# A graph network's kernel: layer 0's two tables in tiles of their own, and the scans of the destination logits inside layer 3's edge phase

## Chip, cores and metric

One core of a Trainium2 chip runs the whole program. The metric is its device time in microseconds, as the median of several runs. Times inside the kernel come from one profiled execution.

## What is computed

A graph with 12,500 nodes of 128 features and 200,000 edges sorted by destination passes four layers. Each starts with a layer norm and a relu and adds its result to the node features. Layer 0 is an attention over edges with a leaky relu, layer 1 a plain sum of messages by source, layer 2 a continuous filter on edge distances, layer 3 an attention with four heads. The change touches layers 0 and 3. Cut to them:

```
# layer 0
feat_src = (x @ W_src + b_src).reshape(N, H, D)
feat_dst = (x @ W_dst + b_dst).reshape(N, H, D)
e = feat_src[s_idx] + feat_dst[d_idx]        # then leaky relu, score, softmax over d_idx
# layer 3
Wh = (h @ W.T).reshape(N, H, D)
attn = (concat([Wh[src], Wh[dst]], -1) * a[None]).sum(-1)
attn = leaky_relu(attn, 0.2) + edge_feat @ W_e.T
# softmax of attn over the edges of a destination, weighted sum of Wh[src]
```

The term of `attn` that comes from `Wh[dst]` has four numbers per node (one per head), kept in the table `ar_tab`. Every edge of a destination needs the same four.

## The kernel before

Edges are padded to 200,704 and laid out with 1568 consecutive edges on each of 128 partitions (`S` = 1568). Nodes are padded to 12,544, 98 per partition (`NT`), in 14 groups of 7 (`NG`, `GT`). The program is a row of phases. Each has its own tiles, semaphores and five instruction streams, and ends with a clearing of its semaphores and a barrier of all engines, so a phase starts when the slowest engine of the one before it has ended. The order is: front, edge phase 0, seam, node phase 0-1, scatter phase of layer 1, node phase 1-2, edge phase 2, seam, node phase 2-3, fill, edge phase 3, seam, last node phase.

**Front phase.** For each group of nodes, VectorE norms, TensorE transposes and multiplies, and VectorE's `table(g)` writes the two tables of layer 0 into one tile of 264 columns per node: columns 0 to 131 are the source's features and logits, 132 to 263 the destination's (L393 to L401). SyncE stores the two halves to `tab0s` and `tab0d` in DRAM (L252, L253). In DRAM the 7 nodes of a group lie one after another on each partition's stretch, 132 numbers each. ScalarE, beside its own work, issues two `clear` transfers per group (1848 KB each, zeros into `spread`), and 28 more at the start of edge phase 0. Ahead of the barrier SyncE waits until all table stores have landed, and VectorE's last instruction computes `cut` (L495). In edge phase 0 GpSimd issues 56 gathers, then waits until all clears have landed (`k.cleared`) before it scatters into `spread`.

**The destination's logits of layer 3.** Node phase 2-3 writes `tab3` and `ar_tab` and scatters each node's four logits to `starts`, at the row of its first edge; all other rows of `starts` are zero. The fill phase loads `starts` into `z` (L1749), gathers for each partition the logits of its first destination into column 0 (L1755), and one scan per head (L1761) carries each value on to the following edges of the same destination, by `keep`, which is 0 where a new destination begins. The result is the tile `AR` with heads outermost:

```
v.tensor_tensor_scan(out=k.AR[:, h, :], data0=k.keep[:, 0:S], data1=z[:, :, h], ...)
```

**Edge phase 3.** It takes 56 chunks of 28 edges per partition, 4 buffers deep, 4 chunks a turn. SyncE loads indices (`load_idx`, L1068) and edge features (`load_chunk`, L1076). GpSimd gathers rows of `tab3`, one indirect DMA per edge column, 28 per chunk (L1150), and may start on a buffer when its former chunk is stored. TensorE multiplies the edge features (L1373). VectorE adds row and `AR` (L1214), does the softmax's running maximum with short scans (L1223, L1228), scales the rows (L1238), and sums along the edges with 28 chained instructions (L1263). Edge phase 0 is built alike; its corresponding sum is L1208, which reads from a tile with 132 numbers per edge.

Of the kernel before, what the change touches and what calls it, by code (L numbers as in the profile page):

```python
# [17 lines left out]
P = 128  # L18
HEADS, HDIM = 4, 32
D = HEADS * HDIM  # L20
JC = 28
# [44 lines left out]
def bc_mid(ap, n):  # L66

    return ap.unsqueeze(1).to_broadcast([ap.shape[0], n, ap.shape[1]])
# [48 lines left out]
def front_phase(nc, k, a):  # L117
# [4 lines left out]
    S, NT, NG = k.S, k.NT, k.NG  # L122
    BN, BW = a["dst_blocks"].shape
    KB = BN // P
    TW = 264
    pieces = [(0, 2), (2, 5), (5, 9), (9, NG)]
    with Phase(nc, "front") as ph:
        N3 = [P, GT, D]
# [1 line left out]
        cen, sq = ph.sb("cen", N3), ph.sb("sq", N3)  # L130
        h = [ph.sb(f"h{q}", N3) for q in range(2)]
        hT, rT = ph.sb("hT", [P, GT * P]), ph.sb("rT", [P, GT * P])
        tab = [ph.sb(f"tab{q}", [P, GT, TW]) for q in range(3)]
        fine = [ph.sb(f"fine{q}", [P, GT + 1, BW], I32) for q in range(2)]
        sign = ph.sb("sign", [P, GT + 1, BW], BF)
        below = ph.sb("below", [P, KB, GT * P], BF)
# [67 lines left out]
        def group(g):  # L204
            return slice(g * GT, (g + 1) * GT)
# [5 lines left out]
        @block.sync  # L211
        def _(sp):
            ph.give_credits(sp)
            sp.dma_start(coarse_i[:, :], a["dst_coarse_T"]).then_inc(coarse_in, 16)

            def load_x(n):
                lo, hi = pieces[n][0] * GT, pieces[n][1] * GT
                sp.dma_start(k.X[:, lo:hi, :], x_v[:, lo:hi, :]).then_inc(x_in[n], 16)

            load_x(0)  # L220
            with nc.allow_non_contiguous_dma(reason="the attention vectors and biases as columns"):
                sp.wait_ge(attn_zero, 1)
                for hd in range(HEADS):
                    sp.dma_start(k.attn_cols[hd * HDIM:(hd + 1) * HDIM, hd:hd + 1], a["L0_gnn_attn"][hd:hd + 1, :].rearrange("o c -> c o")).then_inc(attn_in, 16)
                for out, in_ in weights:
                    sp.dma_start(out, in_).then_inc(w_in, 16)
            load_x(1)
            sp.dma_start(dst_i, a["dst"]).then_inc(dst_in, 16)
            sp.dma_start(lastd_i[:, :], a["dst_last"].to_broadcast([P, P])).then_inc(dst_in, 16)
            load_x(2)  # L230
            load_x(3)
            with nc.allow_non_contiguous_dma(reason="a bias column"):
                for out, in_ in loads:
                    sp.dma_start(out, in_).then_inc(dma_in, 16)
            sp.wait_ge(dve_step, 1)
            with nc.allow_non_contiguous_dma(reason="the attention vectors as columns"):
                for hd in range(HEADS):
                    for half in range(2):
                        sp.dma_start(acol[hd * HDIM:(hd + 1) * HDIM, half * 4 + hd:half * 4 + hd + 1],
                                     a["L3_gnn_a"][hd:hd + 1, half * HDIM:(half + 1) * HDIM]  # L240
                                     .rearrange("o c -> c o")).then_inc(acol_in, 16)
            sp.wait_ge(zero_ready, 1)
            sp.dma_start(k.rows0[k.EP:k.EP + 1, :], zrow[0:1, 0:136]).then_inc(zero_out, 16)
            sp.dma_start(k.rows2[k.EP:k.EP + 1, :], zrow[0:1, 0:128]).then_inc(zero_out, 16)
            for g in range(NG):
                q = g % 3
                if g == NG - 2:
                    sp.wait_ge(src_split, 2)
                    for n, t in enumerate((src_hi, src_lo)):
                        sp.dma_start(k.src_parts[n:n + 1, :].rearrange("o (p s) -> (o p) s", s=S), t[:, :]).then_inc(src_out, 16)  # L250
                sp.wait_ge(tab_ready, g + 1)
                sp.dma_start(k.tab0s.rearrange("(p t) c -> p t c", t=NT)[:, group(g), :], tab[q][:, :, 0:132]).then_inc(tab_out[q], 16)  # L252
                sp.dma_start(k.tab0d.rearrange("(p t) c -> p t c", t=NT)[:, group(g), :], tab[q][:, :, 132:264]).then_inc(tab_out[q], 16)  # L253
                if g == 6:
                    sp.wait_ge(misc_free, 1)
                    sp.dma_start(dist[:, :], a["edge_weight"]).then_inc(cut_in, 16)
                    sp.dma_start(src_i, a["src_T"].rearrange("o (p s) -> (o p) s", s=S)).then_inc(src_in, 16)
            sp.wait_ge(src_out, 32)
            sp.wait_ge(zero_out, 32)
            for q in range(3):  # L260
                sp.wait_ge(tab_out[q], len(range(q, NG, 3)) * 32)
# [30 lines left out]
        def _(v):  # L292
# [91 lines left out]

            def table(g):
                q = g % 2
                tb = tab[g % 3]
                pc = psC[:, 0:GT * 256].rearrange("p (t c) -> p t c", c=256)
                sc = psS[:, q * 84:q * 84 + 84].rearrange("p (t c) -> p t c", c=12)
                v.wait_ge(tab_ps, g + 1)  # L390
                if g >= 3:
                    v.wait_ge(tab_out[g % 3], g // 3 * 32)
                ch.step(v.tensor_tensor(tb[:, :, 0:D], pc[:, :, 0:D], bc_mid(k.b0[:, 0:D], GT), ALU.add))  # L393
                ch.step(v.tensor_tensor(tb[:, :, 132:260], pc[:, :, D:2 * D], bc_mid(k.b0[:, D:2 * D], GT), ALU.add))
                v.wait_ge(self_ps, g + 1)
                ch.step(v.tensor_tensor(tb[:, :, 128:132], sc[:, :, 0:4], bc_mid(bsc[:, 0:4], GT), ALU.add))
                if g == 10:
                    ch.step(v.tensor_copy(k.seam[:, :], psS[:, 256:256 + P]))
                    ch.step(v.tensor_copy(k.w3[:, D:D + 8], psS[:, 400:408]))
                ch.step(v.tensor_tensor(k.sself[:, group(g), :], sc[:, :, 8:12], bc_mid(bsc[:, 8:12], GT), ALU.add))  # L400
                v.tensor_tensor(tb[:, :, 260:264], sc[:, :, 4:8], bc_mid(bsc[:, 4:8], GT), ALU.add).then_inc(tab_ready, 1)  # L401

            def edges():

# [591 lines left out]
def edge_phase(nc, k, a, layer):  # L996
# [12 lines left out]
    with Phase(nc, f"e{layer}") as ph:  # L1009
# [27 lines left out]
            eT_ready, r_ready, r_used = ph.sem("eT_ready"), ph.sem("r_ready", credit=4), ph.sem("r_used", credit=4)  # L1037
        if layer == 3:
            floor = ph.sb("floor", [P, HEADS, JC])
            eft = [ph.sb(f"eft{z}", [16, JC * P]) for z in range(2)]  # L1040
            attr_in = [ph.sem(f"attr_in{z}") for z in range(2)]
        if layer == 2:
# [21 lines left out]
        def _(sp):  # L1064
# [18 lines left out]

            for q in range(BUFS):
                load_idx(q, bass.ds(q * JC, JC))
            if layer == 0:

                def load_arg(n):
# [48 lines left out]

        @block.gpsimd
        def _(pool):
            if layer == 0:  # L1140
                pool.indirect_dma_start(fcarry[:, :], None, k.tab0d, bass.IndirectOffsetOnAxis(ap=k.first_dst[:, 0:1], axis=0)).then_inc(first_in, 16)

# [24 lines left out]
        def _(v):  # L1167
# [14 lines left out]
            if layer == 0:  # L1182
# [3 lines left out]
                ch.link(v.tensor_scalar(fcarry[:, :], fcarry[:, :], k.cont[:, 0:1], None, ALU.mult))  # L1186
                fill(0, 0, 0)

            def chunk(i, q, final):
                at = i * (BUFS * JC) + q * JC  # L1190
                c1 = i * BUFS + (q + 1)
# [19 lines left out]
                    top = sc  # L1211
                if layer == 3:

                    ch.link(v.tensor_tensor(sc[:, :, :], rq[:, :, 128:132].rearrange("p j h -> p h j"), k.AR[:, :, bass.ds(at, JC)], ALU.add))  # L1214
                    ch.link(v.scalar_tensor_tensor(out=sc[:, :, :], in0=sc[:, :, :], scalar=0.2, in1=sc[:, :, :], op0=ALU.mult, op1=ALU.max))
                    v.tensor_tensor(sc[:, :, :], sc[:, :, :], scv, ALU.add).then_inc(scp_used[z], 1)
                    v.wait_ge(scp_used[z], i * (BUFS // 2) + (q // 2 + 2))
                    ch.link(v.tensor_scalar(floor[:, :, :], sc[:, :, :], -1e9, None, ALU.max))
                    top = floor
# [516 lines left out]
            v.tensor_tensor(row[:, D:132], row[:, D:132], dg[:, 1, 0:HEADS], ALU.add).then_inc(fixed, 1)  # L1736


def fill_phase(nc, k):

    S = k.S
    with Phase(nc, "fill") as ph:
        z = ph.sb("z", [P, S, HEADS])
        z_in, first_in, filled = ph.sem("z_in"), ph.sem("first_in"), ph.sem("filled")
        block = ph.block()

        @block.sync
        def _(sp):
            sp.dma_start(z[:, :, :], k.starts[0:k.EP, :].rearrange("(p s) c -> p s c", s=S)).then_inc(z_in, 16)  # L1749

        @block.gpsimd
        def _(pool):

            pool.wait_ge(z_in, 16)
            pool.indirect_dma_start(z[:, 0, :], None, k.ar_tab, bass.IndirectOffsetOnAxis(ap=k.first_dst[:, 0:1], axis=0)).then_inc(first_in, 16)  # L1755

        @block.vector
        def _(v):
            v.wait_ge(first_in, 16)
            for h in range(HEADS):  # L1760
                v.tensor_tensor_scan(out=k.AR[:, h, :], data0=k.keep[:, 0:S], data1=z[:, :, h], initial=0.0,  # L1761
                                     op0=ALU.mult, op1=ALU.add).then_inc(filled, 1)


def gnn_program(nc, a):
    k = Ctx()
    k.EP = a["dst"].shape[0] * a["dst"].shape[1]
# [22 lines left out]
    with ExitStack() as st:  # L1790
# [38 lines left out]
        edge_phase(nc, k, a, 2)  # L1829
        seam_phase(nc, k, a, 2)  # L1830
        node_phase(nc, k, a, 2, 3)
        k.AR = sb("AR", [P, HEADS, k.S])
        fill_phase(nc, k)
        edge_phase(nc, k, a, 3)
        seam_phase(nc, k, a, 3)
        node_phase(nc, k, a, 3, None)
# [60 lines left out]
```

## Time and profile before

| | |
|---|---|
| median of 3 runs | 10593.32 us (10591.97 to 10603.13) |
| profiled execution | 10592.27 us |
| its span, first to last instruction | 10590.5 us |
| busy, VectorE / GpSimd | 5837.5 us (55%) / 7724.7 us (73%) |
| busy, TensorE multiply / load | 5462.8 us (52%) / 4452.5 us (42%) |
| mean DMA rate | 130 GB/s |

Busy shares are averages over phases with different limits, so each phase has to be read by itself. PE is TensorE's multiply and PEld its weight load, DVE is VectorE, ACT ScalarE, POOL GpSimd and SP SyncE; a q behind the name means its sequencer or an instruction that issues a DMA. "Idle before" names what ended the wait ahead of an instruction; "issue" stands for time in which the engine waited for nothing that the profile shows.

### The profile page before, as it was taken

The page shows a single profiled execution, that of the slowest core. Times are in us where ns is not written, and L with a number is a line of the kernel's source. Part 1 is how long each engine was busy: PE and PEld are TensorE (multiplying, and loading weights), DVE is VectorE, ACT ScalarE, POOL GpSimd, SP SyncE. Part 2 cuts the span into 40 slices and gives each one's busy share as a digit, 9 for nine tenths or more (in the row PEclk, how much of TensorE's full clock was granted, in tenths as well). Part 3 has the DMA queues.
Part 4 walks back from the last instruction along what each step waited for, and adds up shares of the span by engine and source line. Part 5 has one row for each costly group of instructions (what it writes and reads, how often), then busy time and mean ns, then how long its engine had stood idle before and what let it go on. Part 6 is the DMA issues. An engine that isn't in the chain of part 4 may idle for free. (4 is left out here: it accounts for less than half of the span.)

```text
span 10590.5 us, 101671 instructions
## 1 busy us (share of the span) xinstructions
PE 5462.8 (52%) x26343; PEld 4452.5 (42%) x26343; DVE 5837.5 (55%) x14765; ACT 2253.2 (21%) x4309; POOL 7724.7 (73%) x6982
## 2 busy tenths in 40 slices
PE   6066656563475555555552278676775433333330
PEld 5066556563364444444441244343443333333330
DVE  8078777776564444444441745454544355555555
ACT  3011111111343333333331133333322200000003
POOL 3477777775688888888888077777776677777775
PEclk7577777776555555555555555656656655555555
DMA  9655555553365555555554533434343244444442
GB/s 320 270 191 204 189 189 189 190 189 107 106 110 88 88 87 88 86 89 87 84 87 45 194 120 124 127 125 126 122 129 88 65 113 120 113 119 113 119 113 84
DMA packets 600010, 1376.49 MB, mean 130 GB/s; under 512 B 172405, under 2 KB 429274, under 8 KB 548418
## 3 DMA queue, kind: packets, MB, share of 16 engines
q0 software_dynamic: 400176, 461.91, 24.5%
q1 hardware_dynamic: 191418, 805.43, 21.5%
q10 hardware_dynamic: 8064, 105.98, 2.4%
q14 instruction: 316, 2.59, 0.1%
q8 instruction: 36, 0.59, 0.0%
HBM read 737.57 MB, written 635.23 MB: 130 GB/s over the span
## 5 line engine op out<-in xcount | busy, mean ns | idle before, releaser
L1150 POOL DMA_INDIRECT e_row<-tab,e_sidx x3136 | 2988.0, 953 | 1226.8 <-issue 955.2
L1501 POOL DMA_INDIRECT by_src<-e_sums,e_to x1568 | 2494.3, 1591 | 532.4 <-issue 377.4
L1150 POOL DMA_INDIRECT e_row<-tab0s,e_sidx x1568 | 1507.6, 961 | 486.5 <-issue 477.6
L1263 DVE SCALAR_TENSOR_TENSOR e_row<-e_row,e_kb 128x132 f32<-128x132 f32 (+1 forms) x4536 | 1621.2, 357 | 162.3
L1632 PE MATMUL e_sps<-e_f,e_same 128*128 128x128 f32 x3136 | 762.5, 424 | 1141.9 <-issue 1081.6
L1373 PE MATMUL e_scp<-wet,e_eft 16*128 16x4 f32 x3136 | 677.5, 349 | 1290.0 <-DMA e_eft<-in_edge_attr_T 1290.0
L1347 PE MATMUL e_eT<-ident,e_row 128*128 128x128 f32 x3136 | 707.7, 311 | 1045.1 <-DMA e_row<-tab0s,e_sidx 645.8
L1373 PEld LDWEIGHTS e_scp<-wet,e_eft 16*128 16x128 f32 x3136 | 672.8, 327 | 1294.9 <-issue 684.8
L1632 PEld LDWEIGHTS e_sps<-e_f,e_same 128*128 128x128 f32 x3136 | 698.7, 327 | 1183.9 <-issue 1107.6
L985 DVE SCALAR_TENSOR_TENSOR e_f<-e_f,e_kb 128x132 f32<-128x132 f32 x3024 | 1079.4, 357 | 107.9
L1347 PEld LDWEIGHTS e_eT<-ident,e_row 128*128 128x128 f32 x3136 | 547.0, 218 | 1048.8 <-issue 994.8
L1544 DVE TENSOR_TENSOR e_dup<-e_same,before 128x512 f32<-128x512 f32 x392 | 269.5, 688 | 1185.1 <-ACT e_same L1584 1182.4
L1617 PE MATMUL e_vps<-we,e_attr 65*128 65x128 f32 x3136 | 797.2, 434 | 0.0
L1617 PEld LDWEIGHTS e_vps<-we,e_attr 65*128 65x128 f32 x3136 | 683.5, 321 | 167.3 <-issue 107.8
L1581 ACT ACTIVATE e_same<-e_bps,e_scol 128x128 f32<-128x128 f32 x1568 | 446.5, 368 | 1374.8 <-POOLq L1500 1127.6
L1400 PE MATMUL e_wps<-fw,e_u 128*128 128x128 f32 x3136 | 704.5, 395 | 0.0
L1348 PE MATMUL e_eT<-ident,e_f 128*128 128x128 f32 x3136 | 670.9, 299 | 0.0
L1400 PEld LDWEIGHTS e_wps<-fw,e_u 128*128 128x128 f32 x3136 | 602.9, 287 | 146.5 <-issue 146.5
L1383 PE MATMUL e_zps<-e_rbf,fw 51*128 51x512 f32 x784 | 587.9, 881 | 28.7 <-ACT e_rbf L1289 28.7
L1300 ACT ACTIVATE e_rT<-e_eT 128x512 f32<-128x512 f32 x392 | 234.0, 597 | 1478.4 <-PE e_eT L1348 1466.1
L1348 PEld LDWEIGHTS e_eT<-ident,e_f 128*128 128x128 f32 x3136 | 542.3, 216 | 0.0
L1318 ACT ACTIVATE e_u<-e_zps 128x512 f32<-128x512 f32 x392 | 232.6, 595 | 1326.6 <-PE e_zps L1383 1326.0
(303 smaller groups left out, 7496.4 us busy)
## 6 DMA issues: line engine op xcount, KB each, us to landing
rows<-e_row SPq DMA_DIRECT2D x112, 1904.0 KB
e_f<-spread SPq DMA_DIRECT2D x112, 1848.0 KB, 7.6
spread<-zero_rows ACTq DMA_DIRECT2D x56, 1848.0 KB
rows<-e_row SPq DMA_DIRECT2D x56, 1792.0 KB
e_attr<-in_edge_attr_T SPq DMA_DIRECT2D x56, 896.0 KB, 11.2
e_row<-tab,e_sidx POOLq DMA_INDIRECT x3136
by_src<-zero_rows SPq DMA_DIRECT2D x98, 480.0 KB
n_part<-by_src SPq DMA_DIRECT2D x98, 448.0 KB, 6.1
```

The costliest lines, as they stand in the source:

```text
L985: self.ch.link(self.v.scalar_tensor_tensor(out=self.F[:, j, :], in0=prev, scalar=self.kb[:, j:j + 1], in1=self.F[:, j, :], op0=ALU.mult, o ...
L1150: pool.indirect_dma_start(R[q][:, j, 0:GC], None, table, bass.IndirectOffsetOnAxis(ap=sidx[q][:, j:j + 1], axis=0)).then_inc(rows_in[q], 16)
L1263: ch.link(v.scalar_tensor_tensor(out=rq[:, j, 0:SUM], in0=prev, scalar=kb[q][:, j:j + 1], in1=rq[:, j, 0:SUM], op0=ALU.mult, op1=ALU.add))
L1347: pe.matmul(o, R[q][:, 4 * b + j, 0:D], k.ident[:, :], start=True, stop=False)
L1348: mm = pe.matmul(o, F[z][:, 4 * b + j, 0:D], k.ident[:, :], start=False, stop=True)
L1373: mm = pe.matmul(scp[z][:, j * HEADS:(j + 1) * HEADS], eft[z][:, j * P:(j + 1) * P], k.wet[:, :], start=True, stop=True)
L1383: pe.matmul(ring(zps, q * NB + b), k.fw1[lo:lo + 51, :], rbf[q % 2][lo:lo + 51, at:at + 512], start=True, stop=True).then_inc(z_ready, 1)
L1400: mm = pe.matmul(ring(wps, q * NB + b, j), u[:, (4 * b + j) * P:(4 * b + j + 1) * P], k.fw2[:, :], start=False, stop=(j == 3))
L1501: pool.indirect_dma_start(k.by_src[j % SUMS], bass.IndirectOffsetOnAxis(ap=to[q][:, j:j + 1], axis=0), sums[q][:, j, :], None, compute_op= ...
L1581: a1 = act.activation(same[z][:, j, :], bps[z][:, j * P:(j + 1) * P], ACT.Square, bias=scol[:, 4 * b + j:4 * b + j + 1], scale=-1.0)
L1617: mm = pe.matmul(vps[z][:, j * P:(j + 1) * P], attr[w][0:65, (4 * b + j) * P:(4 * b + j + 1) * P], k.we[0:65, :], start=True, stop=True)
L1632: mm = pe.matmul(sps[z][:, j * D:(j + 1) * D], same[z][:, j, :], F[w][:, 4 * b + j, 0:D], start=True, stop=True)
```

## The change

The 264-column tile becomes two tiles of 132 columns, `tabs` and `tabd`, three of each. VectorE writes the same five pieces to them, and the two stores read each tile whole. The fill phase is deleted. Edge phase 3 has a tile `AR` of its own, now with the head innermost. SyncE loads `starts` straight into it, behind the four index loads and ahead of the edge features. GpSimd gathers the first destinations' logits into the small tile `first` ahead of its other gathers. VectorE copies `first` into column 0 and does the four scans in place, ahead of chunk 0. The sum with `AR` reads it with the axes swapped.

```diff
-        tab = [ph.sb(f"tab{q}", [P, GT, TW]) for q in range(3)]
+        tabs, tabd = ([ph.sb(f"{x}{q}", [P, GT, 132]) for q in range(3)] for x in ("tabs", "tabd"))
...
-                sp.dma_start(k.tab0s.rearrange("(p t) c -> p t c", t=NT)[:, group(g), :], tab[q][:, :, 0:132]).then_inc(tab_out[q], 16)
-                sp.dma_start(k.tab0d.rearrange("(p t) c -> p t c", t=NT)[:, group(g), :], tab[q][:, :, 132:264]).then_inc(tab_out[q], 16)
+                sp.dma_start(k.tab0s.rearrange("(p t) c -> p t c", t=NT)[:, group(g), :], tabs[q][:, :, :]).then_inc(tab_out[q], 16)
+                sp.dma_start(k.tab0d.rearrange("(p t) c -> p t c", t=NT)[:, group(g), :], tabd[q][:, :, :]).then_inc(tab_out[q], 16)
...
-                ch.step(v.tensor_tensor(tb[:, :, 132:260], pc[:, :, D:2 * D], bc_mid(k.b0[:, D:2 * D], GT), ALU.add))
+                ch.step(v.tensor_tensor(td[:, :, 0:D], pc[:, :, D:2 * D], bc_mid(k.b0[:, D:2 * D], GT), ALU.add))
...
+            AR, first = ph.sb("AR", [P, S, HEADS]), ph.sb("first", [P, HEADS])
+            ar_in, first_in, ar_filled = ph.sem("ar_in"), ph.sem("first_in"), ph.sem("ar_filled")
...
             for q in range(BUFS):
                 load_idx(q, bass.ds(q * JC, JC))
+            if layer == 3:
+                sp.dma_start(AR[:, :, :], k.starts[0:k.EP, :].rearrange("(p s) c -> p s c", s=S)).then_inc(ar_in, 16)
...
         def _(pool):
+            if layer == 3:
+                pool.indirect_dma_start(first[:, :], None, k.ar_tab, bass.IndirectOffsetOnAxis(ap=k.first_dst[:, 0:1], axis=0)).then_inc(first_in, 16)
...
+            if layer == 3:
+                v.wait_ge(ar_in, 16)
+                v.wait_ge(first_in, 16)
+                ch.link(v.tensor_copy(AR[:, 0, :], first[:, :]))
+                for h in range(HEADS):
+                    v.tensor_tensor_scan(out=AR[:, :, h], data0=k.keep[:, 0:S], data1=AR[:, :, h], initial=0.0,
+                                         op0=ALU.mult, op1=ALU.add).then_inc(ar_filled, 1)
+                v.wait_ge(ar_filled, HEADS)
...
-                    ch.link(v.tensor_tensor(sc[:, :, :], rq[:, :, 128:132].rearrange("p j h -> p h j"), k.AR[:, :, bass.ds(at, JC)], ALU.add))
+                    ch.link(v.tensor_tensor(sc[:, :, :], rq[:, :, 128:132].rearrange("p j h -> p h j"), AR[:, bass.ds(at, JC), :].rearrange("p j h -> p h j"), ALU.add))
...
-def fill_phase(nc, k):
...
-        k.AR = sb("AR", [P, HEADS, k.S])
-        fill_phase(nc, k)
```

## Rows read from the trace of the kernel before

**Rows 1.** Windows: stretch and length in us, busy time per engine, granted clock, DMA share, GB/s.
```profile
0.00:277.50 277.50, 185.60 (x1545) 152.28 (x1545) 227.76 (x411) 81.86 (x159) 103.53 (x113) 0.75 0.94 315
277.50:427.00 149.50, 0.00 (x0) 0.00 (x0) 0.70 (x4) 1.28 (x1) 53.77 (x57) 0.50 0.99 412
8406.00:10401.00 1995.00, 677.52 (x3136) 672.83 (x3136) 1009.98 (x2801) 49.70 (x181) 1494.03 (x1568) 0.50 0.41 114
```
**Rows 2.** Timeline, first scatter of edge phase 0: start, us, engine, instruction, [idle before].
```profile
427.21 1.00 POOL L1161 DMA_INDIRECT spread<-e_f,start_row  x1 [69.60 <-DMA spread<-zero_rows]
```
**Rows 3.** Groups of GpSimd's gathers: 8409 to 8444, 8446 to 10380, layer 0.
```profile
L1150 POOL DMA_INDIRECT e_row<-tab,e_sidx x29 | 27.4, 944 | 27.0 <-DMA e_sidx<-in_src 18.4 <-issue 8.5
...
L1150 POOL DMA_INDIRECT e_row<-tab,e_sidx x1538 | 1465.7, 953 | 468.7 <-issue 468.7
...
L1150 POOL DMA_INDIRECT e_row<-tab0s,e_sidx x1489 | 1432.5, 962 | 453.8 <-issue 453.8
```
**Rows 4.** Timeline, 8360 to 8460: the fill phase and layer 3's start.
```profile
8378.86 0.34 SPq L1749 DMA_DIRECT2D fill_z<-starts  x1
8389.34 0.98 POOL L1755 DMA_INDIRECT fill_z<-ar_tab,first_dst  x1 [18.45 <-DMA fill_z<-starts]
8391.74 13.37 DVE L1761 TENSOR_TENSOR_SCAN AR<-keep,fill_z 128x1568 f32<-128x1568 f32 x4 [37.01 <-DMA fill_z<-ar_tab,first_dst]
...
8406.16 1.77 SPq L1068 DMA_DIRECT2D e_sidx<-in_src  x4
...
8408.76 0.96 POOL L1150 DMA_INDIRECT e_row<-tab,e_sidx  x1 [18.44 <-DMA e_sidx<-in_src]
...
8412.57 24.05 PE L1373 MATMUL e_scp<-wet,e_eft 16*128 16x4 f32 x112 [51.49 <-DMA e_eft<-in_edge_attr_T]
...
8445.19 0.35 DVE L1214 TENSOR_TENSOR e_sc<-e_row,AR 128x112 f32<-128x112 f32 x1 [38.36 <-DMA e_row<-tab,e_sidx]
```
**Rows 5.** SyncE's barrier instructions, 8360 to 8410: count, duration ns, first and last start.
```profile
L91 SPq EVENT_SEMAPHORE  x2: 17/17/17, 8378.8 to 8405.7; - x2
```
**Rows 6.** Edge phase 0's sum of logits: duration ns min/median/max, first and last start.
```profile
L1208 DVE TENSOR_TENSOR e_sc<-e_row,e_f x56: 356/358/423, 591.6 to 2489.0; 128x112 f32<-128x112 f32 x56
```
**Rows 7.** Timeline: gathers beside VectorE, in edge phase 3 and the last node phase.
```profile
9925.94 0.78 DVE L1223 TENSOR_TENSOR_SCAN e_run<-e_ng,last,e_floor 128x28 f32<-128x28 f32 x4
9926.51 1.00 POOL L1150 DMA_INDIRECT e_row<-tab,e_sidx  x1 [0.30 <-issue]
...
10479.31 1.08 DVE L826 TENSOR_TENSOR n3None_scaled<-n3None_scaled,lns 128x896 f32<-128x896 f32 x1
...
10479.43 1.77 POOL L694 DMA_INDIRECT n3None_rg<-rows,end_row  x1 [0.30 <-issue]
...
10481.44 1.08 DVE L788 TENSOR_REDUCE n3None_s<-n3None_sq 128x7 f32<-128x896 f32 x1
10481.51 0.94 POOL L694 DMA_INDIRECT n3None_rg<-rows,end_row  x1 [0.30 <-issue]
```
**Rows 8.** SyncE's own waits, 240 to 280 and 6040 to 6100: total, times, longest us.
```profile
SPq L261 <- DMA tab0d<-front_tab: 8.3, 1, 8.3
...
SPq L684 <- DMA tab<-n_tab: 2.1, 1, 2.1
```
**Rows 9.** Timeline, the front phase's last store and last compute instruction.
```profile
267.06 0.86 SPq L253 DMA_DIRECT2D tab0d<-front_tab  x1
...
271.90 1.79 DVE L495 SCALAR_TENSOR_TENSOR cut<-front_misc 128x1568 f32<-128x1568 f32 x1
```
**Rows 10.** Engines draining at the front phase's end, 262 to 280.
```profile
L87 DVEq DRAIN  x1: 17/17/17, 273.9 to 273.9; - x1
L87 SPq DRAIN  x1: 7/7/7, 276.6 to 276.6; - x1
```
**Rows 11.** DMA, 271 to 272, then SyncE's queue in 6094 to 6098.
```profile
DMA packets 334, 0.17 MB, mean 173 GB/s; under 512 B 6, under 2 KB 334, under 8 KB 334
...
q1 hardware_dynamic: 144, 0.46, 28.7%
```

More of the change, by code:

```diff
@@ L124, in front_phase @@
     KB = BN // P
-    TW = 264
     pieces = [(0, 2), (2, 5), (5, 9), (9, NG)]
@@ L386, in table @@
                 q = g % 2
-                tb = tab[g % 3]
+                ts, td = tabs[g % 3], tabd[g % 3]
                 pc = psC[:, 0:GT * 256].rearrange("p (t c) -> p t c", c=256)
@@ L392, in table @@
                     v.wait_ge(tab_out[g % 3], g // 3 * 32)
-                ch.step(v.tensor_tensor(tb[:, :, 0:D], pc[:, :, 0:D], bc_mid(k.b0[:, 0:D], GT), ALU.add))
-                ch.step(v.tensor_tensor(tb[:, :, 132:260], pc[:, :, D:2 * D], bc_mid(k.b0[:, D:2 * D], GT), ALU.add))
+                ch.step(v.tensor_tensor(ts[:, :, 0:D], pc[:, :, 0:D], bc_mid(k.b0[:, 0:D], GT), ALU.add))
+                ch.step(v.tensor_tensor(td[:, :, 0:D], pc[:, :, D:2 * D], bc_mid(k.b0[:, D:2 * D], GT), ALU.add))
                 v.wait_ge(self_ps, g + 1)
-                ch.step(v.tensor_tensor(tb[:, :, 128:132], sc[:, :, 0:4], bc_mid(bsc[:, 0:4], GT), ALU.add))
+                ch.step(v.tensor_tensor(ts[:, :, 128:132], sc[:, :, 0:4], bc_mid(bsc[:, 0:4], GT), ALU.add))
                 if g == 10:
@@ L400, in table @@
                 ch.step(v.tensor_tensor(k.sself[:, group(g), :], sc[:, :, 8:12], bc_mid(bsc[:, 8:12], GT), ALU.add))
-                v.tensor_tensor(tb[:, :, 260:264], sc[:, :, 4:8], bc_mid(bsc[:, 4:8], GT), ALU.add).then_inc(tab_ready, 1)
+                v.tensor_tensor(td[:, :, 128:132], sc[:, :, 4:8], bc_mid(bsc[:, 4:8], GT), ALU.add).then_inc(tab_ready, 1)
             def edges():
@@ L1736, in _ @@
             v.tensor_tensor(row[:, D:132], row[:, D:132], dg[:, 1, 0:HEADS], ALU.add).then_inc(fixed, 1)
-def fill_phase(nc, k):
[L1741 to L1762, printed above, removed]
 def gnn_program(nc, a):
```

## The prediction

> **What bounds the kernel.** I read the page first for the stages, then a table of windows with one row per stage, then the timeline at the two places that the diff touches. The changed code runs in three stretches [rows 1]. In the front phase (0 to 277.5 us) VectorE is busy 228 us and the DMA engines 94% of the time. In the next 149.5 us all compute engines stand still while the DMA engines are 99% busy with the clears, and GpSimd goes on only when the last clear is down, after an idle time of 69.60 us [rows 2]. In layer 3's edge phase GpSimd issues 1568 gathers one behind another. From the second chunk on it waits for nothing but issue: (1465.7 + 468.7)/1538 = 1.26 us per gather, 1.25 while VectorE idles [rows 3]. VectorE is busy half of that stage and waits for rows. So there GpSimd sets the end, and a microsecond that its first gather moves is a microsecond of the kernel; so is each one that its gathers lose.
>
> **The fill phase goes.** Its timeline [rows 4]: the load of 3136 KB is issued at 8378.86, GpSimd is released at 8389.34, the four scans run from 8391.74 to 8405.11, and SyncE's first index load of layer 3 follows at 8406.16. Between the barrier ahead of the fill phase and the one behind it lie 8405.7 - 8378.8 = 26.9 us [rows 5]. All of it is serial and on the path. Removed: **-26.9**. Barrier, semaphore clearing and phase exit are in it; the new semaphores only lengthen lists that are cleared anyway (0).
>
> **What layer 3's phase gains in work, queue by queue.** The old opening took 8408.76 - 8405.7 = 3.1 us from barrier to first gather, waiting for the index load [rows 4, 5]. Counted from the new barrier at 8378.8:
> - GpSimd: the one gather of `first`, 0.98 + 0.30 us [rows 4], is issued as early as SyncE's first load, 0.5 us behind the barrier, and over by 1.8 us, inside the 3.1 us wait. Cost 0; without that cover 1.3.
> - SyncE: the AR load stands behind the four index loads, so the first index load is not delayed. It starts at 8406.16 + 1.77 - 26.9 = 8381.0, needs the fill's 10.4 us (8378.86 to 8389.3) and perhaps 2 us more beside the gathers, so lands near 8393. The two loads of edge features queue behind it; TensorE's 24.05 us for two chunks [rows 4] then start near 8394, the first chunk's half being over near 8406.
> - VectorE: copy and scans, 0.2 + 13.4 us, end near 8407. The first chunk's rows come at 8445.19 - 26.9 = 8418.3. Scans and TensorE's products are both 11 us early, so they wait on nobody's time; VectorE stood idle 38.36 us there [rows 4].
> - The scans now write in place with a step of four elements. The old ones already read so. No row shows a scan writing so; bounds: no change, or twice as long (13.4 more; rival 3 prices it). I take no change, as the sum with AR, next below, hardly feels a step.
> - The sum with AR now reads it at a step of four. Layer 0 has that sum with a step of 132 elements at 0.36 us against 0.35 [rows 4, 6]: at most 0.01 us in each of 56 chunks, hidden except in the last. 0.
>
> **What the moved scans do to the gathers.** This is the term that is easily missed: in the fill phase GpSimd had nothing to do; now it gathers meanwhile. The last node phase shows it [rows 7]. The gather that starts at 10479.43, while the two-input L826 (both inputs in SBUF, until 10480.39) runs, takes 1.77 us and ends 0.81 us behind that instruction; the one at 10481.51, beside the one-input reduction L788, takes 0.94. A gather is held until the running two-input instruction has ended, and then takes its usual rest. Small scans do it as well: beside the last of four 28-element scans the gather took 1.00. The moved scans have two SBUF inputs (`keep`, `AR`) and last 3.34 us from one start to the next. A gather that starts in a scan ends 0.8 us behind it, the next starts at 1.1 us, inside the following scan, and is held again. So four gathers pass in the 13.4 us. From the first held start, at x (0 to 1.25 us) into the first scan, to the first free start lie 13.4 + 1.1 - x; four gathers would have taken 5.0. Loss 9.5 - x, middle **+8.9**, nothing of it recovered since GpSimd never idles later. Bounds: 0 if such scans do not hold, 12.7 if one gather waits for all four (13.4 + 1.1 - 0.6 - 1.25, rounded up). Rows at hand stand with one gather per scan: L827, the next two-input instruction, followed L826 without a gap and did not keep the gather. The Trainium skill ("SBUF — State Buffer", Who interferes with whom) says that a VectorE instruction with two SBUF inputs contends with a GpSimd instruction that reads SBUF, and that the shared ports are held for a whole instruction; the trace agrees, 1.77 against 0.94 us.
>
> **The two table tiles.** VectorE's five writes per group keep shape and count. Each store to `tab0s` or `tab0d` now reads 3696 contiguous bytes per partition instead of seven pieces of 528, as they already lie in DRAM. That matters only where somebody waits for a store, and in the front phase only SyncE's last wait does: 8.3 us, for `tab0d` [rows 8]. The last store was issued at 267.06 and VectorE's last instruction ended at 273.69 [rows 9], but SyncE drained at 276.6, against VectorE's 273.9 [rows 10]. Contiguous: the 448 KB store of the phase before layer 2 moves as 144 packets in 28.7% of 4 us, 1.15 us [rows 11], and is waited for only 2.1 us [rows 8]. Two such stores behind the last clear (near 269) land before 273. Then VectorE's `cut` ends the phase: 276.6 - 273.9 = **-2.7**, passed on in full, as the clears start at that barrier and end the next stretch. The waits of that phase list no other for a store, so nothing more comes of the freed DMA time. Bounds: 0 and 2.7.
>
> By the Trainium skill's page "DMA: Bandwidth & Descriptors" (Specifications), 512 bytes are enough for line rate, so pieces of 528 would gain nothing by merging; that is a rival below. The trace leans against it: 334 packets fill the engines for 1 us at 173 GB/s [rows 11].
>
> **Sum** against the profiled execution, 10592.27: -26.9 - 2.7 + 8.9 = -20.7, 10571.6. The median shown lies 1.05 higher: **10572.6 us**. Measurement of this kernel can tell about 0.2%, 21.2 us, from no change; my sum is 0.5 us short of that line, so the two verdicts are near even.
>
> **Rivals.**
> 1. The scans hold no gathers. For it: beside the small ones only 0.06 us shows, against 0.83 beside L826. -26.9 - 2.7 = -29.6, 10563.7. Chance 0.14.
> 2. The merged stores land no sooner, or something else ends the front phase: -26.9 + 8.9 = -18.0, 10575.3. For it: 528 bytes is no tiny piece. Against: [rows 8, 11]. 0.10.
> 3. The scans in place last twice as long. Still one gather passes per scan, so the whole 13.4 us are lost to GpSimd, and VectorE, 2 us late for chunk 0, catches up: -20.7 + 13.4 = -7.3, 10586.0. Against it: [rows 4, 6], a step cost 0.01 us in 0.35. 0.08.
> 4. Slower: the gathers of layer 3 are held more often throughout, since the instruction that reads AR and all behind it fall otherwise against them. They average 953 ns beside VectorE's work, 944 where it idles, 962 in layer 0 [rows 3]. A loss of 21.2 over before needs (20.7 + 21.2)/1568 = 27 ns more per gather, three times the step to layer 0's mean; the time is then over 10614.5. 0.04.
> The forecast has 0.62, the remaining 0.02 I give to a larger gain.
>
> **From these to the numbers.** The forecast's own spread is x (0.6 either way) and the pattern of held gathers, 9 ns x 1568 = 14 us if it vanished and as much if it became layer 0's; I take a third, 5. Of its 0.62 that puts 0.28 beyond 21.2 us of gain and 0.34 within. Faster: 0.28 + 0.14 + 0.02 = 0.44, rounded up to 0.46 for medians that scatter. Same: 0.34 + 0.10 + 0.08 = 0.52, less 0.02. Slower: 0.04. Range: from rival 1 less 4 us, 10560, two thirds of the way to rival 3, 10583, which takes in a late index load and the 12.7 us of the hold; outside remain rivals 3 and 4 and tails.
>
> **What would show it.** No fill phase, and 3.1 us from barrier to first gather of layer 3. In the first 30 gathers four held ones beside the scans, of about 3 us (3.34 - 1.1 + 0.8), the rest 0.94; without them rival 1 is right. The front phase ends 2.7 us earlier, SyncE no longer the last to drain; stores as 144 packets. Mean gather behind the scans 953. The forecast fails if the scans take another time, if the gathers' mean moves by more than 3 ns, or if the index load comes late.

## The result and the profile after

The changed kernel takes 10578.51 us (median of 20 runs, 10575.14 to 10584.91), beside 10596.01 us for the kernel before in the same comparison. The ratio is 0.9982, with a 95% interval of 0.9975 to 0.9989: 17.5 us less. The interval leaves out 1, so the gain is real, but it stays inside the 0.2% (21.2 us) up to which the prediction counts a kernel as unchanged. The time is 5.9 us above the forecast of 10572.6; 2.7 of these come from the kernel before, whose median here is 10596.01 and not 10593.32. The profiled execution took 10584.11 us, its span is 10582.3.

Windows of the stages that answer to [rows 1] (same columns):

```profile
0.00:276.20 276.20, 185.09 (x1545) 152.00 (x1545) 227.52 (x411) 81.88 (x159) 101.96 (x113) 0.75 0.83 316
...
8386.00:10391.00 2005.00, 677.49 (x3136) 672.81 (x3136) 1022.34 (x2804) 49.74 (x181) 1503.48 (x1569) 0.50 0.42 115
```

In the front phase the DMA engines are busy for less of the time (share 0.94 to 0.83) at the same rate of 315 and 316 GB/s, but the phase is only 1.3 us shorter. In layer 3's stage GpSimd is busy 9.4 us longer, with one gather more.

The timeline of layer 3's start, the answer to [rows 4]:

```profile
8388.64 1.77 SPq L1069 DMA_DIRECT2D e_sidx<-in_src  x4
8388.96 0.98 POOL L1144 DMA_INDIRECT e_first<-ar_tab,first_dst  x1 [8.66 <-POOLq L91]
8390.45 0.43 SPq L1088 DMA_DIRECT2D e_AR<-starts  x1
8403.05 0.17 DVE L1197 COPY e_AR<-e_first 128x4 f32<-128x4 f32 x1 [14.37 <-DMA e_AR<-starts]
8403.25 13.38 DVE L1199 TENSOR_TENSOR_SCAN e_AR<-keep,e_AR 128x1568 f32<-128x1568 f32 x4
8436.68 0.36 DVE L1228 TENSOR_TENSOR e_sc<-e_row,e_AR 128x112 f32<-128x112 f32 x1 [19.29 <-DMA e_row<-tab,e_sidx]
```

GpSimd alone in the same stretch, beside the scans of 8403.25 to 8416.63:

```profile
8403.81 3.62 POOL L1155 DMA_INDIRECT e_row<-tab,e_sidx  x1 [0.30 <-issue]
8407.74 3.00 POOL L1155 DMA_INDIRECT e_row<-tab,e_sidx  x1 [0.30 <-issue]
8411.05 3.02 POOL L1155 DMA_INDIRECT e_row<-tab,e_sidx  x1 [0.30 <-issue]
8414.37 3.01 POOL L1155 DMA_INDIRECT e_row<-tab,e_sidx  x1 [0.30 <-issue]
8417.68 0.94 POOL L1155 DMA_INDIRECT e_row<-tab,e_sidx  x1 [0.30 <-issue]
```

The four of 3.0 to 3.6 us stand between gathers of 0.94. From the first held start to the next free start lie 8417.68 - 8403.81 = 13.87 us; four gathers take 5.0, so 8.87 us are lost. The gap in [rows 4] before the sum with AR, 38.36 us, is now 19.29: the scans used it, and end 20 us before the rows are there.

The two barrier ends and the gathers behind them, the answers to [rows 5] and [rows 3]; first SyncE's barrier instruction ahead of the stage, then the group from 8418 to 10380, then the last gather:

```profile
L91 SPq EVENT_SEMAPHORE  x1: 17/17/17, 8388.2 to 8388.2; - x1
```
```profile
L1155 POOL DMA_INDIRECT e_row<-tab,e_sidx x1554 | 1480.4, 953 | 473.6 <-issue 473.6
```
```profile
10370.43 0.94 POOL L1155 DMA_INDIRECT e_row<-tab,e_sidx  x1 [0.30 <-issue]
```
The last gather of the kernel before:
```profile
10379.38 0.94 POOL L1150 DMA_INDIRECT e_row<-tab,e_sidx  x1 [0.30 <-issue]
```

Barrier to first gather is 8391.31 - 8388.2 = 3.1 us (8391.31 is the group's first start), as before, and the mean behind the scans is 953 ns, as before.

**The account of the two profiled executions** (10592.27 and 10584.11, 8.2 us apart). Each term is the difference of a start in one and in the other:
- the first scatter, which waits for the clears: 427.21 to 426.20, -1.0
- from there to the barrier ahead of layer 3's part: 8378.8 to 8388.2, which with the 1.0 is +10.4 in stages that the change doesn't touch
- barrier to first gather: 29.96 to 3.1, -26.9
- the gathers of layer 3, first to last start: 1970.6 to 1979.1, +8.5 (8.87 lost beside the scans, 0.4 less elsewhere)
- the rest: +0.8.

The +10.4 is put down to scatter between executions and not to the change. Most of it, 8.0, lies between the last gather of edge phase 2 and the barrier behind node phase 2-3: 307.4 us in the profile of before, 315.4 in that of after. In the ten profiles of this study it was between 307.4 and 317.0. The longest belongs to `tables_only`, whose code there is that of before, so two executions of the same stage differ by 9.6 us. Its two rows, the last gather of edge phase 2 and the load behind the barrier:

```profile
8070.81 0.95 POOL L1149 DMA_INDIRECT e_row<-tab,e_sidx  x1 [0.30 <-issue]
...
8387.86 0.35 SPq L1748 DMA_DIRECT2D fill_z<-starts  x1
```

So a term of 2 or 3 us has to be read from the stage where it arises; the difference of two spans can't show it.

### The profile page after: what moved, and what is told of

The parts are those of the page before. It is cut to its first block and busy times, and to the rows that moved or that the text cites. A ratio compares the mean times of both kernels' runs of the same rounds, so it can differ in the third digit from the quotient of the medians.

```text
span 10582.3 us, 101649 instructions
## 1 busy us (share of the span) xinstructions
PE 5423.3 (51%) x26343; PEld 4435.6 (42%) x26343; DVE 5840.1 (55%) x14766; ACT 2253.7 (21%) x4309; POOL 7735.6 (73%) x6982
## 3 DMA queue, kind: packets, MB, share of 16 engines
q1 hardware_dynamic: 169914, 805.43, 21.2%
## 5 line engine op out<-in xcount | busy, mean ns | idle before, releaser
L1414 PE MATMUL e_wps<-fw,e_u 128*128 128x128 f32 x3136 | 681.3, 385 | 0.0
L1397 PE MATMUL e_zps<-e_rbf,fw 51*128 51x512 f32 x784 | 563.5, 848 | 27.9 <-ACT e_rbf L1303 27.9
L1317 ACT ACTIVATE e_wx<-e_df 128x112 f32<-128x112 f32 x112 | 30.0, 268 | 2282.1 <-DVE e_df L1248 2282.1
```

The costliest lines, as they stand in the source:

```text
L1397: pe.matmul(ring(zps, q * NB + b), k.fw1[lo:lo + 51, :], rbf[q % 2][lo:lo + 51, at:at + 512], start=True, stop=True).then_inc(z_ready, 1)
L1414: mm = pe.matmul(ring(wps, q * NB + b, j), u[:, (4 * b + j) * P:(4 * b + j + 1) * P], k.fw2[:, :], start=False, stop=(j == 3))
```

## Experiments

All ratios are to the kernel before, measured on the same chip between the same runs. In the first four it had 10596.56 us, in the last four 10592.64.

**1. The two table tiles alone** (`tables_only`): the first hunks of the diff, with the fill phase kept.

> The kernel before with the two table tiles alone. Theory (forecast): the stores land before VectorE's cut, so the next phase starts about 2.7 us earlier, or about 1.4 us if TensorE's products run at the lower granted clock as in the changed kernel's profile: 10593.3 to 10594.7 against the 10596 of the kernel before. Rival (528-byte pieces are as good): SyncE still drains last, no gain, 10596. In the profile: VectorE drains behind SyncE in the rival, ahead of it nowhere in the theory; packets of the stores 144 each instead of many more.

Measured: 10595.90 us, ratio 0.9999 (0.9990 to 1.0008). The time can't tell 0 from 2.7. The trace can. VectorE's last instruction of the phase, and its first behind the barrier:

```profile
272.08 1.79 DVE L494 SCALAR_TENSOR_TENSOR cut<-front_misc 128x1568 f32<-128x1568 f32 x1
275.18 0.17 DVE L1168 MEMSET last<- 128x132 f32 x1 [1.31 <-PEq L91]
```

SyncE issues the last store at 267.19 (0.43 us) and waits 2.9 us for it (8.3 before), so it is down at 270.5, and VectorE's `cut` ends the phase at 273.87. The next phase starts at 275.18 where it started at 277.63, 2.45 us earlier, and the first scatter comes at 425.15 in place of 427.21, 2.1 us earlier. The 0.4 between them isn't explained.

**2. The moved scans alone** (`move_only`): the rest of the diff, the tables in one tile as before.

> The kernel before with the moved scans alone. Theory: fill phase away -26.9, four held gathers +8.9, together -18.0, so about 10578. Rival (the scans hold nothing by themselves): -26.9, about 10569. If the move gave less than 18 elsewhere, for instance in the node phase ahead of it, it shows here as over 10580.

Measured: 10577.64 us, ratio 0.9982 (0.9973 to 0.9991), so 18.9 us, where the theory had 18.0. The scans again hold four gathers: 3.94, 2.97, 3.01 and 3.02 us. With the whole change at 0.9982 too, the tables add nothing that these runs can tell. This run's front phase, whose code is that of before, also ended early:

```profile
273.30 1.79 DVE L495 SCALAR_TENSOR_TENSOR cut<-front_misc 128x1568 f32<-128x1568 f32 x1
276.40 0.17 DVE L1175 MEMSET last<- 128x132 f32 x1 [1.31 <-PEq L91]
```

Here the unmerged store was waited for only 4.8 us, to 274.4, and `cut` ended behind it, at 275.09. What differs is TensorE ahead of the last group. The products that VectorE waits for, in the profiles of before and of the changed kernel:

```profile
259.96 3.24 PE L570 MATMUL front_psC<-w,front_hT 128*128 128x256 f32 x14
```
```profile
260.00 4.46 PE L569 MATMUL front_psC<-w,front_hT 128*128 128x256 f32 x14
```

In this run they took 4.48 us from 260.11. The window around them (columns as in [rows 1]), before, then after:

```profile
255.00:262.00 7.00, 5.99 (x21) 3.89 (x21) 3.53 (x6) 2.71 (x5) 0.00 (x0) 0.76 1.01 371
```
```profile
255.00:262.00 7.00, 5.99 (x16) 3.76 (x17) 3.57 (x6) 2.67 (x5) 0.00 (x0) 0.55 0.87 357
```

TensorE does the same work from the same start, but from 255 to 262 its granted clock is 0.55 in one execution (nearly always the lower level, 1.2 GHz) and 0.76 in the other. The form of the tables doesn't decide it: of ten profiles, five had 0.76 (both forms among them), five 0.55 to 0.57 (both forms too). What does is open. There is one profile of each kernel, so nothing shows that the same kernel takes both values; and all four kernels that keep the fill phase had 0.76, while of the six with the moved scans only `double_scans` had it, though their code up to there differs in nothing but the tables. At the lower clock VectorE's chain ends 0.5 to 1.4 us later. In `move_only` the unmerged stores are then hidden behind it. Against this profile the changed kernel's next phase starts only 0.13 us earlier (276.27), and that is VectorE's chain ending earlier; no store ends either phase.

The clock isn't all. The unmerged pair was issued 1.4 us later in `move_only` than in the kernel before, and still landed 1.8 us earlier (274.4 against 276.2). From 268 to 272 us the queue that carries the clears still moved 0.47 MB in the kernel before, and 0.18 MB in `move_only`, so fewer clears ran beside the pair. That these set the landing is argued from such numbers and not tested.

**3. The scans with `keep` in PSUM** (`psum_keep`): VectorE, idle then, first copies `keep` to PSUM, and the scans read it there.

```diff
+            kp = ph.ps("kp", [P, 2048])
...
+                ch.link(v.tensor_copy(kp[:, 0:S], k.keep[:, 0:S]))
                 v.wait_ge(ar_in, 16)
...
-                    v.tensor_tensor_scan(out=AR[:, :, h], data0=k.keep[:, 0:S], data1=AR[:, :, h], initial=0.0,
+                    v.tensor_tensor_scan(out=AR[:, :, h], data0=kp[:, 0:S], data1=AR[:, :, h], initial=0.0,
```

> The changed kernel with keep copied to PSUM first, so that the scans have one input in SBUF and one in PSUM. Theory (two SBUF inputs hold a gather until the instruction ends): no gather beside the scans takes over 1.1 us, the last gather of layer 3 comes 8.9 us earlier, about 10569.6 against 10578.5. Rival (a long scan holds gathers whatever it reads): four gathers of 3 us as before, 10578.5.

Measured: 10569.96 us, ratio 0.9976 (0.9967 to 0.9985). The same scans take the same time, and the gathers beside them theirs:

```profile
8398.34 13.37 DVE L1201 TENSOR_TENSOR_SCAN e_AR<-e_kp,e_AR 128x1568 f32<-128x1568 f32 x4
8398.62 0.94 POOL L1156 DMA_INDIRECT e_row<-tab,e_sidx  x1 [0.30 <-issue]
...
10357.09 0.94 POOL L1156 DMA_INDIRECT e_row<-tab,e_sidx  x1 [0.30 <-issue]
```

No gather is held, and layer 3's gathers take 10357.09 - 8386.13 = 1971.0 us from first to last, as before the change (8386.13 is the first one's start). The scans are as long as they were, so the hold comes from the second SBUF input and not from the length of the scan. It was worth 8.1 us by this stretch (1979.1 - 1971.0) and 8.5 by the medians. This version is the fastest of the study: 26.6 us under the kernel before, where the change as it stands gains 17.5. The two intervals overlap a little (0.9967 to 0.9985, and 0.9975 to 0.9989).

**4. Twice the scans** (`double_scans`): four more, each from `keep` and `AR` into a scratch tile, ahead of the four.

```diff
+                for h in range(HEADS):
+                    ch.link(v.tensor_tensor_scan(out=extra[:, :], data0=k.keep[:, 0:S], data1=AR[:, :, h], initial=0.0,
+                                                 op0=ALU.mult, op1=ALU.add))
```

> The changed kernel with four more scans of the same size, each into a scratch tile, ahead of the four. Theory (one gather passes per scan): eight held gathers of about 3 us, 13.5 us more of scans in which four more gathers pass, so +13.5 - 4 x 1.25 = +8.5 us, about 10587. Rival 1 (no hold, the gathers lose their time to the index loads or the AR transfer): no change, 10578.5. Rival 2 (one gather waits for all scans in a row): +13.5, 10592. VectorE would end the scans near 8430 and the rows come only at 8445, so its lateness adds nothing.

Measured: 10587.31 us, ratio 0.9992 (0.9983 to 1.0001), 8.8 us over the changed kernel's 10578.51 (8.2 by the two gains) and 0.3 from the theory's 10587. The extra scans and the gathers beside them:

```profile
8397.44 13.80 DVE L1200 TENSOR_TENSOR_SCAN e_extra<-keep,e_AR 128x1568 f32<-128x1568 f32 x4
8397.67 3.94 POOL L1156 DMA_INDIRECT e_row<-tab,e_sidx  x1 [0.30 <-issue]
8401.92 3.15 POOL L1156 DMA_INDIRECT e_row<-tab,e_sidx  x1 [0.31 <-issue]
...
8411.27 13.38 DVE L1203 TENSOR_TENSOR_SCAN e_AR<-keep,e_AR 128x1568 f32<-128x1568 f32 x4
8412.29 3.19 POOL L1156 DMA_INDIRECT e_row<-tab,e_sidx  x1 [0.30 <-issue]
```

Eight held gathers for eight scans, one each; 8425.70, the next free start, less 8397.67 and 10.0 makes 18.0 us lost, twice the 8.9. The stretch from layer 3's first gather to its last is 1988.2 us, 9.0 more than the changed kernel's. Both rivals (no hold, and one gather waiting for all scans) fall.

**5 and 6. What merging is worth to a store** (`pieces_x5`, `merged_x5`): the kernel before and `tables_only`, each with the last group's pair of stores issued five times, one pair behind another.

```diff
+                for again in range(5 if g == NG - 1 else 1):
+                    if again:
+                        sp.wait_ge(tab_out[q], (len(range(q, NG, 3)) + again - 1) * 32)
```

> The kernel before with the last group's pair of table stores (924 KB in pieces of 528 bytes) issued five times, each pair waiting for the one before it to land. The four extra pairs have the DMA engines nearly to themselves, the clears being down. Forecast's theory (pieces move at 173 to 290 GB/s): 3.3 to 5.5 us of transfer a pair and about 2 us until it is seen, so 5.3 to 7.5 us a pair, 21 to 30 us in all, nearly all of it on the path: 10617 to 10626. Rival (pieces of 528 bytes move as fast as 3696 contiguous ones): the same per pair as in merged_x5.

> The kernel before with the two table tiles and the same five-fold pair, now 3696 contiguous bytes per partition. Theory: 2.3 us of transfer at 400 GB/s and about 2 us until it is seen, 4.3 us a pair, 17 us in all, of which some 3 lie beside VectorE's last work: about 10610. The difference to pieces_x5 per pair is what merging is worth where a store is waited for: 1.0 to 3.2 us by the theory, 0 by the rival.

Measured: 10618.59 us, ratio 1.0025 (1.0016 to 1.0034), and 10604.27 us, ratio 1.0010 (1.0001 to 1.0020). SyncE's issues, in pieces and merged:

```profile
274.69 0.36 SPq L255 DMA_DIRECT2D tab0s<-front_tab  x1
...
293.81 0.36 SPq L255 DMA_DIRECT2D tab0s<-front_tab  x1
```
```profile
270.74 0.32 SPq L254 DMA_DIRECT2D tab0s<-front_tabs  x1
...
282.57 0.32 SPq L254 DMA_DIRECT2D tab0s<-front_tabs  x1
```

Three pairs in 19.12 us are 6.37 us each in pieces; three in 11.83 are 3.94 each merged. That is 2.43 us a pair, inside the theory's 1.0 to 3.2; the rival's 0 falls. The whole times agree: the medians are 14.3 us apart, and so are the starts of the next phase (302.03 and 287.70). The four further pairs are 9.7 of these; the first pair, which still runs beside clears in pieces, makes 3.95 (274.69 against 270.74). One pair by itself, from the DMA view of the two traces (first 281.5 to 287.5 us, pieces; then 271 to 274.5, merged; GB/s in 40 equal slices):

```profile
GB/s 0 0 0 84 310 303 296 299 299 257 222 282 345 303 289 299 299 285 264 218 232 187 218 190 204 218 169 144 78 14 0 0 0 0 0 0 0 0 0 0
DMA packets 1824, 0.95 MB, mean 158 GB/s; under 512 B 32, under 2 KB 1824, under 8 KB 1824
```
```profile
GB/s 0 0 0 0 0 0 338 296 465 465 338 422 296 380 338 465 465 338 422 338 338 507 338 507 296 507 465 338 422 380 422 465 338 127 0 0 0 0 0 0
DMA packets 288, 0.95 MB, mean 270 GB/s; under 512 B 32, under 2 KB 32, under 8 KB 288
```

The same 0.95 MB take 27 slices of 0.15 us (4.0 us, at 300 GB/s and falling at the end) as 1824 packets, and 28 slices of 0.09 us (2.5 us, some 400 GB/s) as 288. So merged stores do move faster; experiment 2 shows how the front phase can hide it.

**7 and 8. Which instruction holds a gather** (`psum_two`, `psum_one`): `psum_keep` with four further instructions of 3136 elements ahead of its scans, both inputs in SBUF, or one.

```diff
+                    ch.link(v.tensor_tensor(extra[:, :, :], AR[:, 0:S // 2, :], AR[:, S // 2:S, :], ALU.add))
...
+                    ch.link(v.tensor_scalar(extra[:, :, :], AR[:, 0:S // 2, :], 2.0, 1.0, ALU.mult, ALU.add))
```

> psum_keep (whose scans held nothing) with four plain additions ahead of the scans, each with both inputs in SBUF, 3136 elements, about 3.4 us. Theory (any two-input instruction with both inputs in SBUF holds a gather to its end, scan or not): four held gathers, 13.7 + 1.1 - x - 5.0, about +9 to psum_keep: 10579. Rival (only scans do it): no change, 10570.

> psum_keep with four multiply-and-add instructions of one input and constants, over the same 3136 elements. Theory: one input in SBUF holds nothing, no gather over 1.1 us beside them, 10570. Rival (what counts is how long VectorE reads and writes SBUF, not how many inputs it reads): some microseconds more per instruction, up to 10579.

Measured: 10575.33 us, ratio 0.9984 (0.9975 to 0.9993), and 10571.73 us, ratio 0.9979 (0.9970 to 0.9988). In gain over the kernel before, since these four stand beside another 10592.64: 26.6 us for `psum_keep`, 17.3 with the additions, 20.9 with the one-input instructions. The additions cost 9.3, where the theory had 9:

```profile
8393.53 13.80 DVE L1202 TENSOR_TENSOR e_extra<-e_AR 128x3136 f32<-128x3136 f32 x4
8393.81 3.96 POOL L1157 DMA_INDIRECT e_row<-tab,e_sidx  x1 [0.30 <-issue]
...
8407.37 13.37 DVE L1204 TENSOR_TENSOR_SCAN e_AR<-e_kp,e_AR 128x1568 f32<-128x1568 f32 x4
8408.45 0.94 POOL L1157 DMA_INDIRECT e_row<-tab,e_sidx  x1 [0.30 <-issue]
```

Plain additions hold like scans do. The second expectation missed:

```profile
8395.46 7.28 DVE L1202 TENSOR_SCALAR e_extra<-e_AR 128x3136 f32<-128x3136 f32 x4
8395.73 3.47 POOL L1157 DMA_INDIRECT e_row<-tab,e_sidx  x1 [0.30 <-issue]
8399.50 3.35 POOL L1157 DMA_INDIRECT e_row<-tab,e_sidx  x1 [0.30 <-issue]
8402.77 13.37 DVE L1204 TENSOR_TENSOR_SCAN e_AR<-e_kp,e_AR 128x1568 f32<-128x1568 f32 x4
8403.16 0.94 POOL L1157 DMA_INDIRECT e_row<-tab,e_sidx  x1 [0.30 <-issue]
```

With one input each of the four takes 1.82 us, half of the addition's 3.45, and two gathers are held for two of them each: 8403.16 - 8395.73 - 2.5 = 4.9 us lost. The Trainium skill ("SBUF — State Buffer", Who interferes with whom) names this second case beside the two-input one: a `tensor_scalar` in VectorE's 2-port mode takes the shared ports as well, for the whole instruction. The trace agrees, 3.47 and 3.35 us in place of 0.94. The shape of the hold is another one, though. Beside two SBUF inputs a gather ended 0.8 us behind the instruction it started in. Here the two end 0.1 us behind the second instruction, at 8399.20 and 8402.85, where instructions end near 8399.1 and 8402.7. No run shows why. By the medians the four cost 5.7 us (26.6 - 20.9). That is the rival's "some microseconds", but not for its reason: the scans with `keep` in PSUM read and write SBUF for 13.4 us and hold nothing.

## Why the prediction was right in its main terms, and where it missed

**The fill phase, -26.9: right.** Barrier to first gather went from 29.96 to 3.1 us. The gather of `first` lay inside the wait for the index load. The scans were over 28.4 us behind the barrier (forecast 28.2), and neither they nor the edge features came late: TensorE began at 8405.47, 17.3 us behind the barrier where the prediction had 15.2, and the sum that waits for the rows began only at 8436.68.

**The held gathers, +8.9: right in mechanism, count and size.** Forecast were four gathers of about 3 us and a loss of 9.5 - x. The first start lay x = 0.56 us into the first scan, which makes 8.94; 8.87 were lost. In `move_only` x was 0.28, the rule gives 9.22, and the rows 8411.99 - 8397.83 - 5.0 = 9.2. Taking the second input out of SBUF gave it back, doubling the scans doubled it, and additions do it too. The evidence for the rule had been one instruction in the last node phase [rows 7]; the 0.06 us beside small scans, which spoke for rival 1, is the same rule with little left to wait for: that gather ended at 9927.51, 0.79 us behind the last small scan (9926.72). Rival 1 is refuted for scans of this size by experiments 3 and 4.

**The scans in place, 0: right.** They take 3.40 us each, one starting just before the last has ended, and 13.38 in all, against 13.37 [rows 4]. Rival 3 is out. The sum with AR takes 0.36 us against 0.35, as said, and the gathers' mean didn't move (953 and 953), so rival 4 is out.

**The tables, -2.7: the term that was mis-sized.** Its steps held: 144 packets per tile, down at 270.5 to 271.6 instead of 276.2, `cut` then ending the phase. The Trainium skill ("DMA: Bandwidth & Descriptors", Specifications) gives 512 bytes as the least transfer for the full rate. The measurement differs and decides: pieces of 528 bytes cost 2.43 us a pair more than merged ones. What failed was the step that took 276.6 - 273.9, read from one execution, as what the phase always waits for a store. VectorE's chain ends between 273.7 and 275.1, with TensorE's granted clock at 255 to 262, and the unmerged pair was down at 276.2 in one profile, at 274.4 in `move_only`, and at 274.7 in `pieces_x5`, where the next pair left at 274.69. So 2.5 us of it stood out in the first, 0.8 in the third, nothing in the second. Merging is worth 0 to 2.5 us by these three profiles, 1.1 in their mean; whether that goes by execution or by kernel is open. In the two accounted profiles the first scatter moved by 1.0. Of rival 2 only the second reason holds: "something else ends the front phase" is what happens in `move_only`. Its total, -18.0, lies nearer to the measured 17.5 than the forecast's -20.7, but the interval of 11.7 to 26.5 holds both.

**The sum.** -26.9 - 1.1 + 8.9 = -19.1, beside 17.5 measured for the whole change (11.7 to 26.5 by its interval) and 18.9 for the moved scans alone. The remaining 1.6 us is less than these runs can resolve, and isn't explained. That the time fell on the "same" side of the 21.2 us line says little for the forecast, which stood 0.5 us from it.

## What to carry to other kernels

Before work is moved beside an engine that sets the end, ask what the two share: here VectorE's instructions with two SBUF inputs stopped GpSimd's gathers until they ended, and so did a fast one with a single input (the multiply-and-add of 1.82 us). Reading one operand from PSUM was a cheap way out. A wait of 2 or 3 us that is read from one execution is uncertain by as much, if engines meet there whose times vary; look at what ends next behind it, and in a second profile. And a store that gets faster is worth only what stands out behind the last instruction beside it.

## What was not expected of the hardware

- A one-input multiply-and-add of 3136 float32 elements, SBUF to SBUF, takes 1.82 us where the two-input addition takes 3.45, and a gather that meets it is held across two such instructions (3.47 us), not one. Four of them cost the gathers 4.9 us, in the 7.3 us that they take.
- The copy of 1568 float32 elements from SBUF to PSUM took 1.79 us, and the one gather that started in it, that of `first`, 0.98 us, as with VectorE idle: it holds nothing.
- The granted clock from 255 to 262 us fell into one of two groups (0.76, or 0.55 to 0.57) in ten profiles of the same products. The last 14 of them ended between 263.2 and 263.5 us, or between 264.1 and 264.6.
- One stage that no edit touched, from the last gather of edge phase 2 to the barrier behind node phase 2-3, took 307.4 to 317.0 us over ten profiles.
